# Two one-hot matrices per pair by two TENSOR_SCALARs in place of one TENSOR_TENSOR, in a graph network's attention layer

### What does this kernel compute?

```python
def _L2_gnn_ref(x, edge_index, edge_attr, lin_l_w, ..., bn_beta):
    xl = (x @ lin_l_w.T + lin_l_b).reshape(n, HEADS, C)
    xr = (x @ lin_r_w.T + lin_r_b).reshape(n, HEADS, C)
    src = jnp.concatenate([edge_index[0], ar])
    dst = jnp.concatenate([edge_index[1], ar])
    m = jax.nn.leaky_relu(xl[src] + xr[dst], NEG_SLOPE)
    alpha = jnp.sum(m * att, axis=-1)
    amax = jax.ops.segment_max(alpha, dst, num_segments=n)
    ealpha = jnp.exp(alpha - amax[dst])
    denom = jax.ops.segment_sum(ealpha, dst, num_segments=n)
    w = ealpha / (denom[dst] + 1e-16)
    out = jax.ops.segment_sum(xl[src] * w[:, :, None], dst, num_segments=n)
    h = jax.nn.relu(out.reshape(n, HC) + conv_bias)
    ...
```

### Which lines change?

One VectorE instruction that compares the row 0 to 127, spread over the pair's two tiles, with the two local-row columns, spread over 128 elements, becomes two instructions, one for each tile, that compare the row with one scalar per partition. The matrices are the same, and the semaphore is raised by the second.

```diff
                 if later(i, s, SLOTS, 2):
                     dve.wait_ge(f_sum, n - 1)
-                v.tensor_tensor(oh[:, s % 2], iota[:].unsqueeze(1).to_broadcast([P, 2, P]),
-                                local2[:, y, 2 * j:2 * j + 2].unsqueeze(2).to_broadcast([P, 2, P]), ALU.is_equal).then_inc(f_oh, 1)
+                for u in range(2):
+                    last = v.tensor_scalar(oh[:, s % 2, u], iota[:], local2[:, y, 2 * j + u:2 * j + u + 1], None, ALU.is_equal)
+                last.then_inc(f_oh, 1)
```

### Where does the old version spend its time?

How to read it: one execution, slowest core, us unless ns; L and a number is a source line. 1 busy time by engine, 2 the same in 40 slices (tenths; PEclk the granted TensorE clock), 3 DMA queues, 4 the chain that set the end, 5 groups by cost and what they waited for, 6 DMA issues and landing times. The chain is left out here.

```text
span 8155.3 us, 115186 instructions
## 1 busy us (share of the span) xinstructions
PE 5465.7 (67%) x24882; PEld 3639.9 (45%) x24883; DVE 4915.4 (60%) x12773; ACT 2339.4 (29%) x10229; POOL 5197.9 (64%) x5046
## 2 busy tenths in 40 slices
PE   2566621113639799456655656655599999999995
PEld 2566610001314444345554545544455555555553
DVE  3677871114528788888888888887544343334344
ACT  0000000000000200257766766767522222222225
POOL 4777777778860420477777777774077777777773
PEclk8777855556869899656666666666655555555555
DMA  9611101222326456233332333335022222222224
GB/s 354 200 8 7 8 5 22 23 37 92 123 72 196 155 192 204 55 81 82 79 79 75 79 78 76 79 79 69 12 57 55 55 55 55 55 55 55 55 55 39
DMA packets 679215, 654.89 MB, mean 80 GB/s; under 512 B 531005, under 2 KB 565018, under 8 KB 670554
## 3 DMA queue, kind: packets, MB, share of 16 engines
q0 software_dynamic: 160640, 230.49, 13.6%
q1 hardware_dynamic: 357758, 302.70, 13.1%
q10 hardware_dynamic: 160348, 116.45, 4.5%
HBM read 522.52 MB, written 126.66 MB: 80 GB/s over the span
## 5 line engine op out<-in xcount | busy, mean ns | idle before, releaser
L782 POOL DMA_INDIRECT big<-tab,big x1664 | 1687.2, 1014 | 1038.7 <-DMA big<-recd_dram 446.6
L796 POOL DMA_INDIRECT g<-tab,rec x1664 | 1573.4, 946 | 840.7 <-issue 466.7
L747 POOL DMA_INDIRECT atab<-x x1568 | 1708.4, 1090 | 595.0 <-issue 499.0
L929 ACT ACTIVATE msg<-big,g 128x32 f32<-128x32 f32 x6656 | 1494.7, 307 | 259.1 <-PE ps L1178 244.0
L1178 PE MATMUL ps<-msg,oh 128*128 128x136 f32 x3328 | 870.4, 405 | 454.4 <-DVE big L1677 352.2
L1826 DVE TENSOR_TENSOR oht<-ps,g 128x256 f32<-128x256 f32 x832 | 353.0, 424 | 1207.1 <-issue 457.0
L1244 PE MATMUL ps<-msg,oh 128*128 128x129 f32 x3328 | 1021.1, 462 | 35.7 <-DVE big L1503 35.5
L1244 PEld LDWEIGHTS ps<-msg,oh 128*128 128x128 f32 x3328 | 775.5, 323 | 577.2 <-ACT msg L969 279.4
L1234 PE MATMUL ps<-w31b,zt 16*128 16x256 f32 x1664 | 1012.8, 710 | 5.1 <-ACT zt L962 5.1
L1077 PE MATMUL ps<-big 128*128 128x512 bf16 (+1 forms) x3224 | 733.1, 380 | 364.7 <-DMA big<-atab 329.1
L1178 PEld LDWEIGHTS ps<-msg,oh 128*128 128x128 f32 x3328 | 673.8, 277 | 581.2 <-issue 329.3
(11 more groups left out here) (354 smaller groups left out, 7688.1 us busy)
## 6 DMA issues: line engine op xcount, KB each, us to landing
big<-atab SPq DMA_DIRECT2D x124, 800.0 KB, 4.8
atab<-big ACTq DMA_DIRECT2D x62, 1568.0 KB, 8.5
big<-atab SPq DMA_DIRECT2D x124, 768.0 KB, 4.6
xr<-drow SPq DMA_DIRECT2D x105, 512.0 KB
big<-tab,big POOLq DMA_INDIRECT x1664
g<-tab,rec POOLq DMA_INDIRECT x1664
atab<-x POOLq DMA_INDIRECT x1568
xr<-lin_dram ACTq DMA_DIRECT2D x832, 8.0 KB
```

The lines of the kernel that those rows point to most:

```text
L747: gp.indirect_dma_start(out=atab1, out_offset=bass.IndirectOffsetOnAxis(ap=idxall[:, t:t + 1], axis=0), in_=cntall[:, t:t + 1], in_offset= ...
L782: gp.indirect_dma_start(out=rows[:, s, u, :], out_offset=None, in_=tab2, in_offset=bass.IndirectOffsetOnAxis(ap=recb[:, y, 2 * j + u, 0:1] ...
L796: gp.indirect_dma_start(out=g[:, s, u, 0:D], out_offset=None, in_=table, in_offset=bass.IndirectOffsetOnAxis(ap=rec[:, k, 2 * (q % 2) + u, ...
L929: sc.activation(msg[:, s % 2, u, h * C:h * C + C], rows[:, s, u, h * C:h * C + C], ACT.Copy, scale=wback[:, y, 0, u, j * H + h:j * H + h + 1])
```

### What were the times without the change?

| | before |
|---|---|
| median of 3 runs | 8139.75 us (8138.82 to 8147.05) |
| the profiled execution | 8157.13 us, its span 8155.3 us |
| mean granted TensorE clock | 0.654 |
| busy: PE, DVE, ACT, POOL | 67%, 60%, 29%, 64% of the span |
| the attention layer's pairs, from 4500 to 5000 us: DVE, ACT, PE, POOL busy | 414.33, 344.63, 298.12, 363.55 us of 500 |

### What was expected?

VectorE in program order was taken to set the attention layer's pace: +60 ns a pair over 832 pairs, +50 us, of which 28/32 counts, +44 us. Predicted 8184 us, range 8158 to 8212; slower 0.82.

### Faster or slower?

Run time went up by 0.58%.

| | before | after |
|---|---|---|
| median | 8141.63 us (4 runs) | 8190.17 us (8187.9 to 8191.31, 4 runs) |
| ratio to before | | 1.0058, 95% interval 1.0041 to 1.0076 |
| span of the profiled execution | 8155.3 us | 8189.5 us |
| mean granted TensorE clock | 0.654 | 0.645 |
| attention layer, from its first row sum (L1626) into `oh` to its last | 3421.0 to 5678.5 us, 2257.5 us | 3414.3 to 5715.4 us, 2301.1 us |

The change made the kernel slower by 48.5 us; the interval of the ratio allows 33 to 62 us. The attention layer alone grew by 43.6 us in the profiled executions; the last layer did not grow. The profiled execution of the kernel before, 8157.13 us, was 15.5 us longer than its median, that of the kernel after only 1.1 us longer than its own, so the two spans differ by 34.2 us and not by 48.5. Lengths of stages come from one execution each, and a few us between them mean nothing.

A forecast was written before the change was run, and what follows sets the result against it.

The forecast's parts named there:

- a quiet slot: Attention layer, 1.96 us from one row sum to the next pass, VectorE never waiting; a longer one-hot step delays the next.
- The size of 60 ns: One-hot step, 479 ns a pair in the last layer's form against 419 ns; +50 us over 832 pairs.
- the second instruction's fixed part: One-hot step, elements as many as before, so this alone was held to make the +60 ns a pair.
- The share that hides: About four of 32 slots, where VectorE waits for TensorE, hide the longer step; 28/32 of 50 us leaves +44 us.
- The strongest rival: GpSimd's row gathers set the average pace and absorb VectorE's extra time; about 8142 us; chance of within 0.2% was 0.13.
- Collisions: One-hot step, two instructions meeting GpSimd's accesses more often than one: a second 60 ns a pair, +90 us; no separate chance.

The follow-up runs named there:

- one narrow TENSOR_SCALAR: Against the changed kernel, only the first of the two 128x128 TENSOR_SCALARs kept, the second matrix not made; 8055.88 us, ratio 0.9898 to the kernel before.
- one of each: Kernel before, its TENSOR_TENSOR followed by a 128x128 TENSOR_SCALAR that nothing reads, in 786 of 832 pairs; 8278.61 us, ratio 1.0167.

### Why was the prediction right in its time, and what it left out?

**The main cause.** The two instructions hold VectorE 0.060 us longer per pair than the one did (0.397 against 0.337 us from the one-hot's start to the next instruction's start), and VectorE's program order sets the pace of the attention layer: 832 pairs times 0.060 us are 50.1 us. The kernel became 48.5 us slower, and in the profiled executions the layer grew by 43.6 us, from 2257.5 to 2301.1 us. That it is occupation that counts is shown by an instruction that nobody waits for: put behind the old one-hot step, it lengthened the step by 0.199 us and the kernel by 139 us. A smaller part of the layer's growth is idle time of 12.4 us that came with the second instruction at three slots of each loop pass (below).

**The path.** The prediction read from a quiet slot without idle time that VectorE sets the pace. It holds: the slot went from 1.96 to 2.02 us, still without a wait. Over seven other forms of the step, from 0.204 to 0.536 us, the layer followed with 69% to 100% of the step's change, in both directions. The fall of the mean granted TensorE clock in the layer, from 0.65 to 0.63, is not the cause: VectorE's waits for TensorE's L1134 (the right rows spread into PSUM) fell from 221.5 to 216.8 us.

**The size of 60 ns.** It was taken from the last layer, which has the same two-instruction form: 479 ns a pair in the records against 419 ns for the one. The starts say 60 ns too. This was partly luck: the changed kernel's own records show 502 ns, since some are lengthened beside GpSimd without delaying the next instruction. The distance between starts is the surer measure.

**Why 60 ns: this step failed.** The prediction said that as many elements flow as before and that the second instruction's fixed part is what is added. That is one of three terms. By the usual steps and the assumption of a fixed part and a part per element, two TENSOR_TENSORs of 128 take 0.404 us and one of 256 takes 0.337, so 0.067 us is fixed and 0.27 us is for 256 elements. With a constant, two TENSOR_SCALARs of 128 take 0.27 us and one of 256 takes 0.20: the fixed part is the same 0.07 us, but 256 elements take only 0.13 to 0.14 us, half. With a scalar per partition each instruction takes 0.06 us more (two 0.39, one wide 0.26 us). So the change is +0.067 for the second instruction, +0.12 for two scalars, -0.13 for the faster stream, +0.06 in sum. A form that these terms were not taken from agrees: one TENSOR_SCALAR of 128 elements with a scalar per partition would be 0.07 + 0.065 + 0.06, 0.195 us, and its usual step was 0.20 us. The Trainium skill, "VectorE: DVE Perf Modes", section "The perf-mode tier table (the rule you actually need)", gives a float32 tensor_scalar in SBUF twice the rate of a tensor_tensor; this case's trace agrees, with 0.13 to 0.14 us against 0.27 us for 256 elements.

**The share that hides: close by luck.** The prediction took four of 32 slots away, where VectorE waits for TensorE in the batch chain, and so let 87.5% through. The layer let 87% of 50.1 us through, but as a net of several things. VectorE's waits for TensorE's L1134 fell by 4.7 us, as the prediction had it in kind. Its waits for the transfer of the right rows (DMA xr<-drow, 3400 to 5720 us) fell by 7.9 us, from 15.7 to 7.8, which it did not have. Nor did it have this: 12.4 us of idle time came in at three of the 64 slots of the loop's body, 0.35 us each time, with no other engine or transfer to wait for. It came in every kernel whose step is two instructions and in none whose step is one; its cause stays open. Without it the layer would have grown by some 31 us (43.6 - 12.4, an estimate), 62% of 50.1. So idle time as a whole hardly changed (12.4 - 4.7 - 7.9 us). Of the 6.5 us that did not come out, some 2.8 us belong to the last 46 pairs (46 times 0.060), whose one-hot steps lie behind the layer's last row sum, where the time hardly changed (91.0 and 91.5 us); 3.5 us were not traced. By the medians 48.5 us came out, not 43.6, and their interval of 33 to 62 us can't tell the one share from the other.

**The gathers.** The strongest rival was that GpSimd's gathers set the pace and absorb the change. They don't: from 4000 to 5500 us GpSimd waited 133.6 us for VectorE before, 190.1 us after, 244.4 us with the idle instruction, and still 63.4 us with only one narrow TENSOR_SCALAR, where the kernel took 8055.88 us. The prediction put a pair at 2.78 us beside 2.6 us of gathers; 364 gathers in 500 us are 182 pairs of 2.75 us, which changes nothing in this.

**Collisions.** The prediction allowed for a second 60 ns from meeting GpSimd's accesses. In the changed kernel the mean step is only 0.007 us above the usual one (0.397 against 0.39), at most some 6 us in all. They are larger where the one-hot step itself is short: with one wide TENSOR_SCALAR against a constant the mean is 0.251 us, the usual step 0.20.

**Readiness of the matrices.** That TensorE waits for the one-hot matrices was not a cause: the kernel with the idle instruction behind the old step leaves them as early as before and slows all the same, and in the changed kernel TensorE's product (L1178) waited for them 0.3 us in 1500.

### What carries over to other kernels?

On an engine whose program order sets the pace, an instruction is priced by the distance from its start to the next one's start, and here that price counted although nobody waited for the result. Split the price into a fixed part per instruction, a part per scalar operand and a rate per element: a form with twice the rate loses when it needs two instructions with a scalar each for 256 elements (0.39 against 0.337 us). Here the break-even is plain from the terms: the faster stream saves 0.13 us over 256 elements, and the extra instruction and the scalars cost 0.19. Then look at the loop slot by slot: an instruction more can cost beyond its own time, as the 0.35 us of idle at three of 64 slots did here, and a total that fits can be a net.

### What did the runs show of the hardware?

- A scalar per partition costs a TENSOR_SCALAR 0.06 us over a constant, at 128 elements (0.39 against 0.27 us for two) and at 256 (0.26 against 0.20 us).
- The fixed part between starts was 0.07 us for TENSOR_TENSOR and for TENSOR_SCALAR with a constant.
- A TENSOR_SCALAR and GpSimd's indirect DMA instruction can meet: 183 of the 184 steps of the wide constant form that began about 0.6 us after a gather's instruction began took 0.32 to 0.42 us in place of 0.20. The Trainium skill, "SBUF — State Buffer", section "Who interferes with whom", says that a VectorE instruction in a 2-port mode and a GpSimd instruction block each other on a shared port pair, that tensor_scalar can enter such a mode, and that tensor_tensor has none but contends with GpSimd's reads when both its inputs are in SBUF. The trace agrees in that tensor_tensor was hardly touched: two TENSOR_TENSORs of 128 elements took 0.40 to 0.41 us a pair in 619 of 632 cases. It shows the meeting at one phase only, not over the whole 0.94 us of the gather's instruction. Which access of the gather it meets was not measured.
- With two instructions in the step in place of one, VectorE stood idle 0.35 us more at three fixed slots of the 64 in the loop's body, 12.4 us in all, with nothing in the profile that it waited for. It came alike with two TENSOR_SCALARs, with two TENSOR_TENSORs and with one of each. Its cause was not tested.
